# Turning the second norm in 32x32 blocks on VectorE and through DRAM, and taking the router's logits half a block later

## The chip, the cores and the metric

One core of one Trainium2 chip runs the kernel. The metric is device time in microseconds (us), the median of several runs of the whole program; lower is better. TensorE (PE in the profile) multiplies matrices and turns tiles against an identity, VectorE (DVE), ScalarE (ACT) and GpSimd (POOL) do the elementwise work, and SyncE (SP) issues every transfer between DRAM and the on-chip memory SBUF. TensorE writes its results into the banks of PSUM.

## The reference, cut to what matters

A graph attention layer over 3327 nodes of width 256, padded here to 3328, then a routed feed-forward layer:

```python
x = x + attention(layernorm(x), adj)      # masked softmax over all nodes, q = h Wq.T, k = h Wk.T, v = h Wv.T
xhat = layernorm(x)                       # the "second norm"
logits = xhat @ router_w.T                # 64 experts
probs, idx = top_k(softmax(logits), 2)    # each expert keeps its first 256 picks
y = gelu(xhat @ w1.T + b1) @ w2.T + b2    # one shared pair of weights
out = x + y * (sum of the token's gates that were kept)
```

## The kernel before

All products keep near-fp32 accuracy: each operand is split into a high part (rounded by ScalarE with a Copy) and a low part (the rest, a subtraction), and three products are added, high by high, high by low, low by high (`split_product`, lines 630 to 632).

The attention runs in 13 halves, `b` = 0 to 12, of `UNITS` = 13 steps `u` each, so step number `s` = 13 b + u and `ALL` = 169. Two halves (even, odd) make up one block of 512 queries; each half takes half of the keys. The last half, 12 (`WIDE`), holds the last 256 queries against all keys. In step `s` TensorE makes the scores of one key tile (`scores(s)`), VectorE masks them (`mask`, line 1208) and keeps a running maximum (`keep_max`, lines 1288 and 1294). At the end of a half the maximum over its rows is formed by a chain on VectorE and ScalarE: `turn_max`, `quarter_max`, `gather_max`, `join_max`, `spread_max`. Only then can the scores of that half be shifted (`shift`, line 1358 on VectorE, line 562 on GpSimd), exponentiated twice by ScalarE (`exps`, lines 1009 and 1010: high part, then the full value), and their low part taken by GpSimd (`probs_lo`, line 567, tile pT_lo). This follows 14 steps behind the scores. TensorE multiplies by the values (`values`) 16 steps behind the scores. So the first probabilities of a half are shifted in step 1 of the next half and are used by TensorE in step 3 of it, behind `scores` of that step.

Each engine works through its own list in program order: every engine's `step(s)` writes down what that engine does in step `s`, and semaphores hold an instruction back until its operands are there. An engine that waits holds up all that stands behind it in its list.

The second part of the layer is spread over the same halves. Half `b` finishes group `c` = b - 3, that is 256 tokens (`group_in`): attention output at steps 5 and 7, `residual` and `moments` on VectorE, `second_norm` on GpSimd and `normalise` on ScalarE at step 8 (tile xhat: tokens on partitions). Then xhat is turned so that features lie on partitions: `turn_xhat` on TensorE at step 10 makes four 128x128 turns into the PSUM bank route_ps (half of the tile qr_ps), `router_hi` on ScalarE and `router_lo` on VectorE split it at step 11 into r_sb, `logits` on TensorE multiplies it with the router's weights at step 12, and `take_logits` on VectorE reads the logits in the same step. `store_xhatT` writes the turned and split norm to DRAM, from where the feed-forward loads it. Groups 0 to 9 go this way in halves 3 to 12; groups 10 to 12 are turned later, beside the feed-forward. `route` spreads the choice of experts for three groups over three halves in small VectorE instructions.

Behind the scores (steps 169 and on) the feed-forward begins: `hidden(0, p)` is woven between the last `values`, and after them TensorE does `hidden` and `output` for 13 groups without a break in its list. The function bodies below are those that the change touches; the lines that set the order on TensorE in one step are:

```python
if s < ALL:
    scores(s)
...
if u == 10 and g is not None and b < HALVES:
    turn_xhat(g)
if u == 12 and g is not None and b < HALVES:
    logits(g)
...
if s == ALL + 3:
    hidden(0, 1)
...
if s >= DEPTH and not boundary:
    values(s - DEPTH)
```

Of the kernel before, what the change touches and what calls it, by code (L numbers as in the profile page):

```python
# [6 lines left out]
ALU = mybir.AluOpType  # L7
# [20 lines left out]
def build(nc, x, edges, Wq, Wk, WvT, router_wT, w1T_in, b1, w2T_in, b2, out):  # L28
# [28 lines left out]
    with ExitStack() as ctx:  # L57
# [32 lines left out]
        r_sb = sb("r_sb", [P, 2 * KC * B], F32R)  # L90
        x1 = sb("x1", [P, 2, 2, D], F32)
        xhat = sb("xhat", [P, 2, D], F32)
        ident = sb("ident", [P, P], F32)
        before = sb("before", [P, P], BF16)
        ones = sb("ones", [P, P], BF16)
# [32 lines left out]
        o_wide = [s[:].rearrange("p (k q) -> p k q", k=KC) for s in (r_sb, oT_lo)]  # L128
        o_sum = o_sb[:].rearrange("p (k q) -> p k q", k=KC)
        o_narrow = [oT_lo[:, at:at + KC * B].rearrange("p (k q) -> p k q", k=KC) for at in (KC * B, 0)]  # L130
        rT_hi, rT_lo = (r_sb[:, i * KC * B:(i + 1) * KC * B].rearrange("p (k b) -> p k b", k=KC) for i in range(2))


        X_SLOT = (0, 1, 2, 3, 4, 5, 7, 9, 11, 13, 15)
# [37 lines left out]


        x1_out = nc.dram_tensor("x1_out", [GROUPS_OF_QUERIES, P, 2 * D], F32)
        xhatT_out = [nc.dram_tensor(f"xhatT_out{i}", [GROUPS_OF_QUERIES, P, KC * B], F32) for i in range(2)]


# [29 lines left out]
        edges_in = [sem(f"edges_in{i}") for i in range(3)]  # L207
        x1_in = [sem(f"x1_in{i}") for i in range(2)]
        x1_stored = [sem(f"x1_stored{i}") for i in range(2)]
        xhatT_stored = sem("xhatT_stored")  # L210
        xhatT_in = [sem(f"xhatT_in{i}") for i in range(2)]
        final_in = [sem(f"final_in{i}") for i in range(GROUPS_OF_QUERIES)]
# [151 lines left out]
        def _(sp):  # L364
# [45 lines left out]

            def store_xhatT(c):
                sp.wait_ge(router_split, c + 1)
                for half, part in zip(xhatT_out, (rT_hi, rT_lo)):
                    sp.dma_start(half[c], part.bitcast(F32).rearrange("p k b -> p (k b)")).then_inc(xhatT_stored, 16)

            def load_xhatT(b):
                at = (b + 1) % 2
# [15 lines left out]
            for b in range(HALVES):  # L433
                if b == 2:
                    sp.wait_ge(xn_split, UNITS)
                    sp.dma_start(wv_nat, WvT.rearrange("(k p) d -> p k d", p=P)).then_inc(wv_in, 16)
                    sp.dma_start(wv_row, WvT[D - 1:D].broadcast_to([P, D])).then_inc(wv_in, 16)
                    load_residual(1)
                if b == 3:
                    load_residual(0)  # L440
                c = group_in(b)
                if b < HALVES - 1:
                    load_edges(b + 1, 0)
                else:
# [12 lines left out]
                if c is not None:  # L457
                    store_xhatT(c)
                if b < HALVES - 1:
                    load_edges(b + 1, 2)  # L460
                else:
                    load_w1(3)
# [13 lines left out]

            for p in range(FP):
                load_w2(p)
            store_x1(10)
            load_xhatT(1)  # L480
            store_x1(11)
# [26 lines left out]
        def _(pool):  # L508
# [44 lines left out]
            def sums_lo(blk):  # L553
                at_least(pool, attn_ready, 4 * blk)
                for k in range(KC):
                    pool.wait_ge(o_hi_out, KC * blk + k + 1)
                    g.tensor_tensor(o_wide[1][:, k], o_sum[:, k], o_wide[0][:, k], ALU.subtract).then_inc(o_split, 1)

            def shift(h):
                c, u = divmod(h, UNITS)  # L560
                pool.wait_ge(shift_copied, c + 1)
                g.tensor_tensor(slot(h), slot(h), shift_sb[:], ALU.subtract).then_inc(pool_shifted, 1)  # L562
# [22 lines left out]
            def step(s):  # L585
                b, u = divmod(s, UNITS)
                if s in (3, 7, 11):
                    group_norm(2 + s // 4)
                if u == 3 and b % 2 == 1 and 3 <= b < HALVES:
                    sums_lo((b - 3) // 2)  # L590
                if u == 8 and group_in(b) is not None:
                    second_norm(group_in(b))
                ahead = s - SHIFT_AT + 1
                if 0 <= ahead < ALL and ahead % UNITS in pool_shifts(ahead // UNITS):
                    shift(ahead)
                h = s - SHIFT_AT
# [31 lines left out]
        def _(pe):  # L628
# [164 lines left out]

            def logits(c):
                pe.wait_ge(router_split, c + 1)
                for t in range(2):
                    toks = slice(t * P, (t + 1) * P)
                    for k in range(KC):
                        pe.matmul(route_ps[:, t * 2 * E:(t + 1) * 2 * E], rT_hi[:, k, toks], rwT[:, k],
                                  start=(k == 0), stop=False)  # L800
                        mm = pe.matmul(route_ps[:, t * 2 * E:t * 2 * E + E], rT_lo[:, k, toks], rwT[:, k, 0:E],
                                       start=False, stop=(k == KC - 1))
                mm.then_inc(logits_ready, 1)

            def ranks(i):

                start, end = BATCHES[i]
                n = end - start
                pe.wait_ge(picks_ready, i + 1)
                pe.wait_ge(logits_taken, 12 if i == 2 else min(PAIRS * i + PAIRS + 2, GROUPS_OF_QUERIES))  # L810
# [41 lines left out]
            def step(s):  # L852
# [22 lines left out]
                    queries(b, 0)  # L875
                if b % 2 == 1 and 3 <= b < WIDE - 1 and u == 12:
                    queries(b, 1)
                if u == 10 and g is not None and b < HALVES:
                    turn_xhat(g)
                if u == 12 and g is not None and b < HALVES:  # L880
                    logits(g)
                if u == 12 and b == HALVES:
                    turn_xhat(g)
                if s == ALL + 3:
# [67 lines left out]
        def _(act):  # L952
# [70 lines left out]

            def sums_hi(blk):

                at_least(act, xhatT_stored, 32 * 2 * blk)
                at_least(act, logits_ready, 2 * blk)
                for k in range(KC):
                    act.wait_ge(attn_freed, KC * (2 * blk + 1) + k + 1)
                    copy(o_wide[0][:, k], o_sum[:, k]).then_inc(o_hi_out, 1)  # L1030
# [13 lines left out]
                                 scale=rstd2[:, t:t + 1]).then_inc(xhat_ready, 1)  # L1044

            def router_hi(c):
                act.wait_ge(xhat_turned, c + 1)
                at_least(act, xhatT_stored, 32 * c)
                at_least(act, logits_ready, c)
                copy(rT_hi, rT_ps).then_inc(router_hi_out, 1)  # L1050

            def router_exps(i):
                start, end = BATCHES[i]
# [4 lines left out]
            def step(s):  # L1058
# [32 lines left out]
                    copy(wv_hi[:, :, 0:D], wv_nat).then_inc(wv_hi_out, 1)  # L1091
                if group_in(b) is not None and u == (8 if b < HALVES else 10):
                    normalise(group_in(b))
                if u == 11 and group_in(b) is not None and b < HALVES:
                    router_hi(group_in(b))
                i, at = batch_in(b)
                if u == 7 and i is not None and at == 0:
                    router_exps(i)
# [54 lines left out]
        def _(dve):  # L1153
# [218 lines left out]
            def moments(c):  # L1372
# [9 lines left out]
                dve.wait_ge(finish_seq, 7 * c + 7)  # L1382
                v.tensor_scalar(var_eps[:], meanvar2[:, :, 1], EPS, None, ALU.add).then_inc(var2_ready, 1)

            def router_lo(c):
                dve.wait_ge(router_hi_out, c + 1)
                lo(rT_lo, rT_ps, rT_hi).then_inc(router_split, 1)

            def take_logits(c):
                i, at = divmod(c, PAIRS)  # L1390
# [123 lines left out]
            def route(i, at, u):  # L1514
                if at == 0:
                    if u == 1:
                        route_best(i)
                    if u == 6:
                        route_shift(i)
# [3 lines left out]
                        route_order(i)  # L1523
                    if u == 10:
                        route_first(i)
                    if u == 11:
                        route_rest(i)
                if at == 1:
                    if u == 1:
# [21 lines left out]
            def step(s):  # L1551
# [70 lines left out]
                    probs_lo(h - 1)  # L1622
                if u == 3 and b == HALVES:
                    sums_lo((b - 3) // 2)
                if u == 11 and c is not None and b < HALVES:
                    router_lo(c)
                if u == 12 and c is not None and b < HALVES:
                    take_logits(c)
                if s == UNITS - 1:
                    prep_lo(pair)  # L1630
                if s == 6:
# [4 lines left out]
                    quarter_max(b)  # L1636
                i, at = batch_in(b)
                if i is not None and b < HALVES:
                    route(i, at, u)

            for s in range(ALL + SHIFT_AT):
                step(s)
# [35 lines left out]
            for b in range(GROUPS_OF_QUERIES):  # L1678
                for p in range(FP):
                    hidden_lo(b, p)  # L1680
                if b > 0:
                    result(b - 1)
                if b == 0:
                    route_ties2(2)
                    route_order2(2)
                    route_second(2)
# [91 lines left out]
```

## Time and profile before

| | us |
|---|---|
| median of 3 runs | 694.63 (694.55 to 694.84) |
| the profiled execution, its own time | 694.25 |
| span of its instructions | 692.5 |
| TensorE busy in it | 685.5 |
| VectorE, ScalarE, GpSimd busy | 530.1, 350.5, 338.4 |
| scores and attention, halves 0 to 12 | about 14 to 518 of the span |
| feed-forward | about 540 to 692 of the span |

The span runs from the first to the last instruction; the time of a run has 1.75 us more around it. A row of a timeline gives the start (us from the start of the span), the duration, the engine, the line of the kernel, the operation, and the tile written and those read; a bracket at its end tells how long the engine stood idle before it and whose work ended that. Matmuls overlap: the row gives each its own duration of about 0.4 us, and the distance from start to start is what one costs.

### The profile page before, as it was taken

What the parts mean: (1) busy time and instruction counts of PE and PEld (TensorE: products, weight loads), DVE (VectorE), ACT (ScalarE), POOL (GpSimd) and SP (SyncE); (2) the same over time, 40 slices, a digit from 0 to 9 for tenths busy, and PEclk for the clock granted to TensorE, in tenths of its full rate; (3) what the DMA queues carried; (4) which work ended last, traced back from release to release, by engine and by line L of the source; (5) the groups of instructions that cost most, each with busy time, mean ns of one, the idle gap of its engine ahead of it and who ended that gap; (6) DMA issues with size and microseconds to landing.
All of it is one profiled execution on the core that took longest, in us unless ns stands there. A gap on an engine that the chain in (4) does not pass through costs nothing.

```text
span 692.5 us, 11358 instructions
## 1 busy us (share of the span) xinstructions
PE 685.5 (99%) x3987; PEld 596.6 (86%) x3987; DVE 530.1 (77%) x1003; ACT 350.5 (51%) x684; POOL 338.4 (49%) x304
## 2 busy tenths in 40 slices
PE   8999999999999999999999999999989999999998
PEld 5788888888888888888888888888979999999998
DVE  5997868868786888879788988889888653574745
ACT  4666445354444454444543444443557854555562
POOL 4659494845667374754847566673864400000000
PEclk9999999999999999999999999999999999999999
DMA  8101111120201111120112102012042723222211
GB/s 275 46 19 34 54 35 30 58 70 19 77 21 61 47 35 61 35 91 19 33 46 66 62 19 78 20 61 77 29 140 69 271 88 103 67 95 74 67 42 47
DMA packets 32073, 45.70 MB, mean 66 GB/s; under 512 B 3984, under 2 KB 17040, under 8 KB 32016
## 3 DMA queue, kind: packets, MB, share of 16 engines
q1 hardware_dynamic: 32016, 44.97, 20.3%
q8 instruction: 32, 0.52, 0.3%
q14 instruction: 25, 0.20, 0.1%
HBM read 31.33 MB, written 13.63 MB: 65 GB/s over the span
## 4 chain that ended last, share of the span: by engine, by line
PE 94%; POOL 2%; DVE 2%; issue 1%; ACT 0%; DVEq 0%; POOLq 0%
PE score_ps L630 13%; PE score_ps L632 13%; PE score_ps L631 13%; PE attn_ps L740 9%; PE attn_ps L741 9%; PE attn_ps L745 9%; PE attn_ps L630 5%; PE attn_ps L631 5%; PE attn_ps L632 5%; POOL pT_lo L567 1%; PE max_ps L630 1%; PE max_ps L632 1%; PE max_ps L631 1%; PE shift_ps L641 1%; PE qr_ps L779 1%
## 5 line engine op out<-in xcount | busy, mean ns | idle before, releaser
L567 POOL TENSOR_TENSOR pT_lo<-ring,pT_hi 128x512 fp32r<-128x512 f32 x163 | 212.8, 1310 | 179.3 <-ACT ring L1010 174.2
L1009 ACT ACTIVATE pT_hi<-ring 128x512 fp32r<-128x512 f32 x169 | 106.3, 629 | 216.0 <-DVE ring L1358 194.8
L1208 DVE SCALAR_TENSOR_TENSOR ring<-edges_sb,score_ps 128x512 f32<-128x512 uint8 x169 | 115.4, 683 | 72.9 <-PE score_ps L632 66.2
L630 PE MATMUL score_ps<-qT_hi,xnT_hi 128*128 128x512 f32 (+1 forms) x470 | 167.4, 356 | 1.0 <-DVE qT_lo L1157 0.5
L632 PE MATMUL score_ps<-qT_hi,xnT_lo 128*128 128x512 f32 (+1 forms) x470 | 165.8, 353 | 0.0
L631 PE MATMUL score_ps<-qT_lo,xnT_hi 128*128 128x512 f32 (+1 forms) x470 | 165.5, 352 | 0.0
L740 PE MATMUL attn_ps<-pT_hi,xn_hi 128*128 128x512 f32 (+1 forms) x310 | 117.3, 383 | 0.0
L741 PE MATMUL attn_ps<-pT_hi,xn_lo 128*128 128x512 f32 (+1 forms) x310 | 115.3, 377 | 0.0
L1010 ACT ACTIVATE ring<-ring 128x512 f32<-128x512 f32 x169 | 104.1, 616 | 0.0
L630 PEld LDWEIGHTS score_ps<-qT_hi,xnT_hi 128*128 128x128 f32 x470 | 88.3, 188 | 14.6 <-issue 1.1
L632 PEld LDWEIGHTS score_ps<-qT_hi,xnT_lo 128*128 128x128 f32 x470 | 88.2, 188 | 13.4
L631 PEld LDWEIGHTS score_ps<-qT_lo,xnT_hi 128*128 128x128 f32 x470 | 88.3, 188 | 12.8
L1294 DVE TENSOR_TENSOR max_ps<-ring,max_ps 128x512 f32<-128x512 f32 x136 | 94.1, 692 | 3.1
L745 PE MATMUL attn_ps<-pT_lo,xn_hi 128*128 128x512 f32 (+1 forms) x310 | 89.2, 375 | 0.0
L1358 DVE TENSOR_TENSOR ring<-ring,shift_ps 128x512 f32<-128x512 f32 x121 | 81.6, 679 | 0.2
L740 PEld LDWEIGHTS attn_ps<-pT_hi,xn_hi 128*128 128x128 f32 x310 | 58.3, 188 | 9.3
L741 PEld LDWEIGHTS attn_ps<-pT_hi,xn_lo 128*128 128x128 f32 x310 | 58.3, 188 | 9.2
L745 PEld LDWEIGHTS attn_ps<-pT_lo,xn_hi 128*128 128x128 f32 x310 | 55.9, 188 | 11.3
L1157 DVE TENSOR_TENSOR xn_lo<-edges_sb,xn_hi 128x512 fp32r<-128x512 f32 x39 | 27.1, 696 | 49.9 <-ACT xn_hi L956 49.8
L562 POOL TENSOR_TENSOR ring<-ring,shift_sb 128x512 f32<-128x512 f32 x48 | 62.4, 1300 | 0.0
L630 PE MATMUL attn_ps<-xnT_hi,xn_hi 128*128 128x256 f32 x192 | 54.1, 282 | 0.0
L631 PE MATMUL attn_ps<-xnT_lo,xn_hi 128*128 128x256 f32 x192 | 53.5, 279 | 0.0
(215 smaller groups left out, 1135.1 us busy)
## 6 DMA issues: line engine op xcount, KB each, us to landing
edges_sb<-in_edges SPq DMA_DIRECT2D x26, 256.0 KB, 2.7
xhatT_out<-r_sb SPq DMA_DIRECT2D x26, 256.0 KB, 2.4
edges_sb<-in_edges SPq DMA_DIRECT2D x13, 320.0 KB, 2.9
x<-in_x SPq DMA_DIRECT2D x13, 256.0 KB, 2.8
x_out<-x SPq DMA_DIRECT2D x13, 256.0 KB, 2.0
qT_hi<-xhatT_out SPq DMA_DIRECT2D x13, 256.0 KB, 2.8
qT_lo<-xhatT_out SPq DMA_DIRECT2D x13, 256.0 KB, 3.2
ring<-x_out SPq DMA_DIRECT2D x13, 256.0 KB, 5.8
```

The costliest lines, as they stand in the source:

```text
L567: g.tensor_tensor(pT_lo[:, h % 3], slot(h), pT_hi[:, h % 3], ALU.subtract).then_inc(probs_split, 1)
L630: pe.matmul(out_ps, lhs[0], rhs[0], start=start, stop=False)
L631: pe.matmul(out_ps, lhs[0], rhs[1], start=False, stop=False)
L632: return pe.matmul(out_ps, lhs[1], rhs[0], start=False, stop=stop)
L740: pe.matmul(attn_ps[k][:, 0:n], xn_hi[:, m, chans[k]], high, start=(h == 0), stop=False)
L741: pe.matmul(attn_ps[k][:, 0:n], xn_lo[:, m, chans[k]], high, start=False, stop=False)
L745: mm = pe.matmul(attn_ps[k][:, 0:n], xn_hi[:, m, chans[k]], pT_lo[:, h % 3, probs[i]], start=False, stop=False)
L1009: a.activation(pT_hi[:, h % 3], slot(h), ACT.Exp, scale=1 / TINY).then_inc(exp_hi_out, 1)
L1010: a.activation(slot(h), slot(h), ACT.Exp, scale=1 / TINY).then_inc(exp_out, 1)
L1208: v.scalar_tensor_tensor(out=slot(s), in0=edges_here, scalar=1.0, in1=score_ps[s % 2][:], op0=ALU.subtract, op1=ALU.add).then_inc(masked, 1)
L1294: v.tensor_tensor(max_ps[:], slot(s), so_far, ALU.max).then_inc(max_seq, 1)
L1358: v.tensor_tensor(slot(h), slot(h), shift_ps[:], ALU.subtract).then_inc(shifted, 1)
```

## The change

For groups 0 to 9 (`BY_BLOCKS`) the turn leaves TensorE. VectorE turns each 32x32 block of xhat within its 32 partitions and writes it to a new tile xT_sb at step 10 (`turn_xhat`, one transpose instruction of 128x512). SyncE stores xT_sb to DRAM and, when that has landed, loads it back in four transfers of 32 partitions each, which bring the blocks to their partitions (`move_xT`, where `store_xhatT` stood). In the next half ScalarE makes the high part at step 1, behind that step's exponentials; GpSimd, no longer VectorE, makes the low part at step 2; TensorE makes the logits at step 3, ahead of that step's `values`; VectorE takes them at step 3. The split norm lies in new tiles rq_hi and rq_lo, and `store_xhatT(b - 4)` stands at the head of SyncE's list for half `b`. Since logits come later, `route_best` moves from step 1 to step 5 of its half, and for the third batch `route_rest` moves from the last half to the first round of the feed-forward. Groups 10 to 12 stay as they were.

```diff
+        xT_sb = sb("xT_sb", [P, KC * B], F32)
+        rq_hi = sb("rq_hi", [P, KC * B], F32R)
+        rq_lo = sb("rq_lo", [P, KC * B], F32R)
...
+        rT_last = [r_sb[:, i * KC * B:(i + 1) * KC * B].rearrange("p (k b) -> p k b", k=KC) for i in range(2)]
+        rT_first = [s[:].rearrange("p (k b) -> p k b", k=KC) for s in (rq_hi, rq_lo)]
+        BY_BLOCKS = HALVES - 3
+
+        def by_tokens(t):
+
+            return t.rearrange("p k (t g i) -> p k t g i", t=2, g=4)
+
+        xT_moved = xT_sb[:].rearrange("p (g k t i) -> p k t g i", g=4, k=KC, t=2)
...
+            def move_xT(c):
+
+                sp.wait_ge(xhat_turned, c + 1)
+                sp.dma_start(xT_out[c].rearrange("m p x -> p m x"), xT_sb[:].rearrange("p (m x) -> p m x", m=4)) \
+                    .then_inc(xT_stored, 16)
+                sp.wait_ge(xT_stored, 16 * (c + 1))
+                for m in range(4):
+                    sp.dma_start(xT_sb[32 * m:32 * m + 32].rearrange("j (g x) -> j g x", g=4),
+                                 xT_out[c, m].rearrange("(g j) x -> j g x", g=4)).then_inc(xT_in, 16)
...
+                if b > 3:
+                    store_xhatT(b - 4)
...
                 if c is not None:
-                    store_xhatT(c)
+                    move_xT(c)
...
+            def router_lo(c):
+                pool.wait_ge(router_hi_out, c + 1)
+                g.tensor_tensor(by_tokens(rT(c)[1]), xT_moved, by_tokens(rT(c)[0]), ALU.subtract) \
+                    .then_inc(router_split, 1)
...
+                if u == 2 and 4 <= b <= HALVES:
+                    router_lo(b - 4)
...
             def logits(c):
                 pe.wait_ge(router_split, c + 1)
+                if c < BY_BLOCKS:
+                    pe.wait_ge(attn_taken, 4 * (c // 2) + 4)
+                    at_least(pe, logits_taken, c)
+                    at_least(pe, ranks_taken, (c - PAIRS - 1) // PAIRS + 1)
...
-                if u == 10 and g is not None and b < HALVES:
-                    turn_xhat(g)
-                if u == 12 and g is not None and b < HALVES:
-                    logits(g)
+                if u == 3 and 4 <= b <= HALVES:
+                    logits(b - 4)
...
             def router_hi(c):
-                act.wait_ge(xhat_turned, c + 1)
                 at_least(act, xhatT_stored, 32 * c)
                 at_least(act, logits_ready, c)
-                copy(rT_hi, rT_ps).then_inc(router_hi_out, 1)
+                if c < BY_BLOCKS:
+                    act.wait_ge(xT_in, 64 * (c + 1))
+                    copy(by_tokens(rT(c)[0]), xT_moved).then_inc(router_hi_out, 1)
...
-                if u == 11 and group_in(b) is not None and b < HALVES:
-                    router_hi(group_in(b))
+                if u == 1 and 4 <= b <= HALVES:
+                    router_hi(b - 4)
...
+            def turn_xhat(c):
+
+                dve.wait_ge(xhat_ready, 2 * c + 2)
+                at_least(dve, router_split, c)
+                v.transpose(xT_sb[:].rearrange("p (m k t i) -> p t k m i", m=4, k=KC, t=2),
+                            xhat[:].rearrange("p t (k m i) -> p t k m i", k=KC, m=4)).then_inc(xhat_turned, 1)
...
-                    if u == 1:
+                    if u == 5:
                         route_best(i)
...
-                    if u == 11:
+                    if u == 11 and b < WIDE:
                         route_rest(i)
...
-                if u == 11 and c is not None and b < HALVES:
-                    router_lo(c)
-                if u == 12 and c is not None and b < HALVES:
-                    take_logits(c)
+                if u == 10 and c is not None and b < HALVES:
+                    turn_xhat(c)
+                if u == 3 and 4 <= b <= HALVES:
+                    take_logits(b - 4)
...
                 if b == 0:
+                    route_rest(2)
                     route_ties2(2)
```

## Rows read from the trace of the kernel before

**Rows 1.** The page: busy time of each engine, and the chain that ended last by engine.
```profile
PE 685.5 (99%) x3987; PEld 596.6 (86%) x3987; DVE 530.1 (77%) x1003; ACT 350.5 (51%) x684; POOL 338.4 (49%) x304
...
PE 94%; POOL 2%; DVE 2%; issue 1%; ACT 0%; DVEq 0%; POOLq 0%
```
**Rows 2.** Timeline of PE around the turn of half 3.
```profile
142.72 0.60 PE L791 MATMUL qr_ps<-ident,xhat 128*128 128x128 f32 x4
143.07 0.48 PE L740 MATMUL attn_ps<-pT_hi,xn_hi 128*128 128x512 f32 x1
143.39 0.40 PE L741 MATMUL attn_ps<-pT_hi,xn_lo 128*128 128x512 f32 x1
143.62 0.39 PE L740 MATMUL attn_ps<-pT_hi,xn_hi 128*128 128x512 f32 x1
```
**Rows 3.** Timeline of PE around the logits at the end of half 4.
```profile
187.13 0.22 PE L799 MATMUL qr_ps<-rwT,r_sb 128*128 128x128 f32 x1
...
187.94 0.47 PE L740 MATMUL attn_ps<-pT_hi,xn_hi 128*128 128x512 f32 x1
188.25 0.39 PE L741 MATMUL attn_ps<-pT_hi,xn_lo 128*128 128x512 f32 x1
```
**Rows 4.** Timeline of POOL: first pT_lo used in half 5, and in half 12.
```profile
196.46 1.30 POOL L567 TENSOR_TENSOR pT_lo<-ring,pT_hi 128x512 fp32r<-128x512 f32 x1 [1.56 <-ACT ring L1010]
...
479.91 1.30 POOL L567 TENSOR_TENSOR pT_lo<-ring,pT_hi 128x512 fp32r<-128x512 f32 x1 [2.27 <-ACT ring L1010]
```
**Rows 5.** Timeline of PE: behind step 3's scores in half 5; their last in half 12.
```profile
199.01 0.39 PE L630 MATMUL attn_ps<-pT_hi,xn_hi 128*128 128x512 f32 x1
...
481.65 0.28 PE L632 MATMUL score_ps<-qT_hi,xnT_lo 128*128 128x256 f32 x1
```
**Rows 6.** Timeline of DVE at the end of half 4.
```profile
184.68 0.69 DVE L1208 SCALAR_TENSOR_TENSOR ring<-edges_sb,score_ps 128x512 f32<-128x512 uint8 x1 [1.31 <-PE score_ps L632]
...
189.23 0.42 DVE L1393 TENSOR_REDUCE logits_sb<-qr_ps 128x128 f32<-128x256 f32 x1
189.56 0.72 DVE L1324 STREAM_TRANSPOSE max_ps<-block_max 128x512 f32<-128x512 f32 x1
```
**Rows 7.** Groups of instructions by line and shape: count, busy us, mean ns, idle before.
```profile
L567 POOL TENSOR_TENSOR pT_lo<-ring,pT_hi 128x512 fp32r<-128x512 f32 x163 | 212.8, 1310 | 179.3 <-ACT ring L1010 174.2 <-PE attn_ps L745 4.9
L1157 DVE TENSOR_TENSOR r_sb<-qr_ps,r_sb 128x512 fp32r<-128x512 f32 x13 | 8.9, 684 | 0.9 <-ACT r_sb L956 0.9
```
**Rows 8.** Timeline of DVE at the end of half 12.
```profile
506.98 1.60 DVE L1443 SCALAR_TENSOR_TENSOR rest<-first,logits_sb 128x384 f32<-128x384 f32 x1
...
509.09 0.68 DVE L1208 SCALAR_TENSOR_TENSOR ring<-edges_sb,score_ps 128x512 f32<-128x512 uint8 x1
```
**Rows 9.** Timeline of POOL behind half 12.
```profile
508.12 1.63 POOL L611 TENSOR_TENSOR xnT_lo<-edges_sb,xnT_hi 128x512 fp32r<-128x512 f32 x1
...
517.86 1.28 POOL L567 TENSOR_TENSOR pT_lo<-ring,pT_hi 128x512 fp32r<-128x512 f32 x1 [2.12 <-ACT ring L1010]
```
**Rows 10.** Timeline of PE behind half 12: last scores, hidden(0, 1), the value product after it.
```profile
507.44 0.28 PE L632 MATMUL score_ps<-qT_hi,xnT_lo 128*128 128x256 f32 x1
...
516.02 0.28 PE L630 MATMUL score_ps<-qT_hi,xnT_hi 128*128 128x256 f32 x1
...
517.31 0.28 PE L632 MATMUL score_ps<-qT_hi,xnT_lo 128*128 128x256 f32 x1
519.19 0.38 PE L630 MATMUL attn_ps<-pT_hi,xn_hi 128*128 128x256 f32 x1 [1.60 <-POOL pT_lo L567]
```
**Rows 11.** DMA issues by line: count, KB each, median us to landing.
```profile
xhatT_out<-r_sb SPq DMA_DIRECT2D x26, 256.0 KB, 2.4
...
qT_hi<-xhatT_out SPq DMA_DIRECT2D x13, 256.0 KB, 2.8
```
**Rows 12.** Stretches: busy us (count) of PE, PEld, DVE, ACT, POOL, PEclk, DMA, GB/s.
```profile
545.00:598.00 53.00, 53.00 (x467) 52.85 (x466) 27.99 (x58) 29.13 (x63) 3.42 (x4) 1.00 0.33 114
...
514.00:520.00 6.00, 4.04 (x26) 3.41 (x26) 5.74 (x12) 3.44 (x8) 3.02 (x3) 1.00 0.41 131
```

More of the change, by code:

```diff
@@ L130, in build, with rT @@
         o_narrow = [oT_lo[:, at:at + KC * B].rearrange("p (k q) -> p k q", k=KC) for at in (KC * B, 0)]
-        rT_hi, rT_lo = (r_sb[:, i * KC * B:(i + 1) * KC * B].rearrange("p (k b) -> p k b", k=KC) for i in range(2))
+        rT_last = [r_sb[:, i * KC * B:(i + 1) * KC * B].rearrange("p (k b) -> p k b", k=KC) for i in range(2)]
[4 more added lines that the diff above has]
+        xT_moved = xT_sb[:].rearrange("p (g k t i) -> p k t g i", g=4, k=KC, t=2)
+        def rT(c):
+            return rT_first if c < BY_BLOCKS else rT_last
         X_SLOT = (0, 1, 2, 3, 4, 5, 7, 9, 11, 13, 15)
@@ L174, in build @@
         x1_out = nc.dram_tensor("x1_out", [GROUPS_OF_QUERIES, P, 2 * D], F32)
+        xT_out = nc.dram_tensor("xT_out", [BY_BLOCKS, 4, P, P], F32)
         xhatT_out = [nc.dram_tensor(f"xhatT_out{i}", [GROUPS_OF_QUERIES, P, KC * B], F32) for i in range(2)]
@@ L209, in build @@
         x1_stored = [sem(f"x1_stored{i}") for i in range(2)]
+        xT_stored = sem("xT_stored")
+        xT_in = sem("xT_in")
         xhatT_stored = sem("xhatT_stored")
@@ L412, in store_xhatT @@
                 sp.wait_ge(router_split, c + 1)
-                for half, part in zip(xhatT_out, (rT_hi, rT_lo)):
+                for half, part in zip(xhatT_out, rT(c)):
                     sp.dma_start(half[c], part.bitcast(F32).rearrange("p k b -> p (k b)")).then_inc(xhatT_stored, 16)
+            def move_xT(c):
[6 more added lines that the diff above has]
+                                 xT_out[c, m].rearrange("(g j) x -> j g x", g=4)).then_inc(xT_in, 16)
             def load_xhatT(b):
@@ L478, in _ @@
                 load_w2(p)
+            store_xhatT(9)
             store_x1(10)
@@ L795, in logits @@
                 pe.wait_ge(router_split, c + 1)
+                if c < BY_BLOCKS:
+                    pe.wait_ge(attn_taken, 4 * (c // 2) + 4)
+                    at_least(pe, logits_taken, c)
+                    at_least(pe, ranks_taken, (c - PAIRS - 1) // PAIRS + 1)
+                rT_hi, rT_lo = rT(c)
                 for t in range(2):
@@ L809, in ranks @@
                 pe.wait_ge(picks_ready, i + 1)
-                pe.wait_ge(logits_taken, 12 if i == 2 else min(PAIRS * i + PAIRS + 2, GROUPS_OF_QUERIES))
+                pe.wait_ge(logits_taken, 12 if i == 2 else min(PAIRS * i + PAIRS + (1 if i < 2 else 2), GROUPS_OF_QUERIES))
                 if i == 2:
@@ L1024, in sums_hi @@
             def sums_hi(blk):
-                at_least(act, xhatT_stored, 32 * 2 * blk)
-                at_least(act, logits_ready, 2 * blk)
+                at_least(act, attn_ready, 4 * blk)
                 for k in range(KC):
@@ L1046, in router_hi @@
             def router_hi(c):
-                act.wait_ge(xhat_turned, c + 1)
                 at_least(act, xhatT_stored, 32 * c)
                 at_least(act, logits_ready, c)
-                copy(rT_hi, rT_ps).then_inc(router_hi_out, 1)
+                if c < BY_BLOCKS:
+                    act.wait_ge(xT_in, 64 * (c + 1))
+                    copy(by_tokens(rT(c)[0]), xT_moved).then_inc(router_hi_out, 1)
+                else:
+                    act.wait_ge(xhat_turned, c + 1)
+                    copy(rT(c)[0], rT_ps).then_inc(router_hi_out, 1)
             def router_exps(i):
@@ L1383, in moments @@
                 v.tensor_scalar(var_eps[:], meanvar2[:, :, 1], EPS, None, ALU.add).then_inc(var2_ready, 1)
+            def turn_xhat(c):
[3 more added lines that the diff above has]
+                            xhat[:].rearrange("p t (k m i) -> p t k m i", k=KC, m=4)).then_inc(xhat_turned, 1)
             def router_lo(c):
                 dve.wait_ge(router_hi_out, c + 1)
-                lo(rT_lo, rT_ps, rT_hi).then_inc(router_split, 1)
+                lo(rT(c)[1], rT_ps, rT(c)[0]).then_inc(router_split, 1)
             def take_logits(c):
@@ L1512, in gate, with route @@
                 v.tensor_tensor(gates[:, start:end], best[:, 4, 0:n], best[:, 5, 0:n], ALU.mult).then_inc(gates_ready, 1)
-            def route(i, at, u):
+            def route(i, at, b, u):
                 if at == 0:
-                    if u == 1:
+                    if u == 5:
                         route_best(i)
@@ L1638, in step @@
                 if i is not None and b < HALVES:
-                    route(i, at, u)
+                    route(i, at, b, u)
             for s in range(ALL + SHIFT_AT):
```

## The prediction

> **What bounds the kernel now.** I read the page first. TensorE is busy 99% of the span and makes 94% of the chain that ended last [rows 1], so time is won only by taking work from TensorE's list or lost by making it wait. The next view is TensorE's timeline: from half 3 to the end of half 12 one matmul starts 0.23 us behind the other without a gap, and the view of waits names, apart from the start of the kernel, only one place with waits worth telling, just behind half 12, where the values wait for pT_lo, at most 1.60 us [rows 10]. So outside that place every engine is ahead of TensorE, and the question is by how much. Third, therefore, I followed the chain at the end of a half through the timelines of VectorE, ScalarE and GpSimd, from the mask of step 12 to the first pT_lo of that half. It ends at 197.76 in half 5 [rows 4], and TensorE comes for it, behind the scores of step 3, at 199.01 [rows 5]. That slack of 1.25 us is all there is at this point of a half, and the change hangs new work on it.
>
> **What leaves TensorE.** Without the four turns the value product that starts at 143.07 would start at 142.72, and the next 0.23 later, at 142.95; it starts at 143.39 [rows 2]. One group's turns cost 0.44 us, less than their 0.60 of busy time as matmuls overlap. Ten groups give 4.4 us, nine of them (halves 3 to 11) 3.96.
>
> **What moves on TensorE.** The logits take 187.13 to 187.94, and the first matmul behind them runs on to the next in 0.31 where 0.23 is usual [rows 2, 3]: 0.89 us. They are not saved, but they leave the stretch between the scores of step 12 and step 3 of the next half. TensorE therefore comes to step 3 0.89 us earlier than now, counted from the scores of step 12, from which the maximum's chain starts.
>
> **What the logits now wait for.** At step 3 TensorE's list reads scores, logits, values. The logits wait for router_lo on GpSimd. That stands in GpSimd's list behind the pT_lo of step 1, which is the very first pT_lo of the half (the one above), though its own operands are there long before. ScalarE's router_hi stands behind the exponentials of that pT_lo, but is shorter than the pT_lo beside which it runs, so it isn't on the chain. The chain itself becomes shorter by what VectorE loses in step 12: take_logits, 0.33 from its start to the next [rows 6].
>
> Price of router_lo: GpSimd has no such row with runs of 32 elements. Its contiguous subtraction of 128x512 takes 1.31 (mean of 163) [rows 7], its slowest of that size 1.63 [rows 9]; a lower end under 1.30 is excluded by those 163. I take 1.31, the mean over all, and keep 1.63 for the range. From the end of a pT_lo to the matmul that waited for it are 0.05 us (517.86 + 1.28 to 519.19) [rows 9, 10].
>
> For half 5: router_lo ends at 197.76 - 0.33 + 1.31 = 198.74, the logits start at 198.79; TensorE is there at 199.01 - 0.89 = 198.12. It waits 0.67 us. In general the wait is 1.92 minus the present slack. Half 12: pT_lo ends at 481.21 [rows 4], the scores of step 3 at 481.77 (last start and 0.12) [rows 5], slack 0.56, wait 1.36. The same two rows of the other seven halves give a slack of 1.16, 1.16, 1.18, 1.35, 1.24, 0.95 and 1.34 (halves 4, 6, 7, 8, 9, 10, 11), so waits of 0.76, 0.76, 0.74, 0.57, 0.68, 0.97 and 0.58. All nine: 7.1 us of new waits, against 3.96 saved.
>
> The page "GPSIMD Engine Reference" of the Trainium skill, section "When to use GPSIMD", sends two-input elementwise work to VectorE, as GpSimd is about 2 times slower at it. The trace agrees: the same subtraction took 684 ns on VectorE [rows 7] against 1310. By VectorE's row each of ten waits would be 0.63 us shorter and the sum below 6.3 us less, 693.0; as the change is written the sum goes by GpSimd's.
>
> **Behind half 12.** Here TensorE already waits, so what counts is when the values of step 172 start (519.19 now). The chain is earlier: the last scores start their last matmul at 507.44 [rows 10], the mask of step 168 starts only at 509.09, since route_rest (506.98, 1.60 and more) keeps VectorE [rows 8]. With route_rest gone and the turn 0.44 gone from TensorE the mask can start at about 507.4 (507.44 less 0.44, the matmul's own 0.28 and an estimate of 0.1 for the signal), 1.7 earlier; take_logits gives 0.33 more. So this pT_lo ends not at 519.14 but at about 517.15. But now router_lo of group 9 follows it (518.46), then at 518.51 the logits (0.81), then hidden(0, 1), which stands behind them in the list and takes 1.41 (516.02 to 517.31 and 0.12) [rows 10]; now it runs during the wait. The values start at about 520.75: 1.56 us later than now, the tenth turn counted. TensorE's list has no gap from there to the end, so nothing of it comes back.
>
> **What I cost at nothing, and its cover.** VectorE's transpose: its row of the same size takes 0.72 [rows 6]; it takes the place of a subtraction of 0.68 and falls ahead of the mask of step 11, where VectorE idles 1.31 (from 183.37 to 184.68 in half 4) [rows 6]. Were that gone, up to 0.7 a half. The transfers: store 2.4, four loads of 2.8 [rows 11] and four issues of some 0.4, about 7 us, from step 10 to step 1 of the next half, where router_hi asks for them, some 12 us in half 5 (from 183.37 + 0.72 to the pT_lo at 196.46) [rows 4, 6]. 5 us must be lost before ScalarE waits; behind it in its list stand exponentials, so each us beyond would be a us. SyncE waits in move_xT for the store; behind it stands the third part of the edges, which waits for the mask of step 12 anyway. store_xhatT at the head of a half waits until step 2; behind it stand edges that wait for the mask of step 4. Behind router_lo on GpSimd stand the next pT_lo, for which GpSimd now idles longer than 1.3. take_logits in step 3 stands on VectorE behind a mask that starts later than the logits end. route_best at step 5 and route_rest (1.1 alone) in the feed-forward fall where VectorE is busy 28 us of 53 [rows 12].
>
> **The sum.** -3.96 + 7.1 + 1.56 = +4.7 us. On the profiled execution, 694.25 (a span of 692.5 and 1.75 around it), that is 698.95; the median of the runs lies 0.38 above that execution, so I say 699.3, 0.7% slower.
>
> **Rivals.** *The logits find their operands ready* (faster). Place: step 3 of nine halves. If the chain came 0.7 to 1.4 us sooner or TensorE later, only the 3.96 and the last place remain: 694.63 - 3.96 + 1.56 = 692.2, or 690.2 with that place free too. It decides where the nine waits sum to less than 2.4. For it speaks that VectorE loses work in steps 11 and 12; against it that the chain was counted from its own rows with that loss taken off. 9%. *Gain and waits cancel*: the nine waits near 0.27 each give 694.6. It needs a router_lo of 0.9, which no row has. 5%. *Much dearer*: runs of 32 double router_lo (ten times 1.3: 712), or the transfers take over 12 us and ScalarE waits for them, 2 us late in nine halves being 717. No row shows transfers this slow in the halves. 6% for all above 704. *The clock*: the granted clock is 1.00 throughout, also where TensorE is busy 4.04 of 6 us [rows 12]; the new wait ahead of the last logits is some 4 us, longer than any in this trace. Should it fall to 1.2 GHz for as long as it waited, that is 2 us more, 701.3, in my range. "TensorE: Matmul & The Clock Gate" of the Trainium skill, Part 1, says that an idle array falls back to 1.2 GHz; no run here shows it. I give that 10%, within the main case.
>
> **How the numbers follow.** The waits behind router_lo hold 80% (the clock's 10% in it). With 1.63 for router_lo ten times 0.32 is added: 702.5; a start 0.1 later behind GpSimd, as the first matmul after a wait may need its weights, adds 1: 703.5. Downward, a chain 0.2 shorter at ten places gives 697.3, and 0.3 shorter 696.3. The range 696 to 703.5 leaves out the two cheaper rivals (14%) and the dear one (6%). A change under 0.2% (1.4 us) can't be told from none here: faster 0.10, same 0.06, slower 0.84.
>
> **What the profile after will show if this is right.** TensorE's busy time about 4 us less, and idle time of some 0.6 to 0.8 ahead of the logits of nine halves (about 1.4 in half 12), given to router_lo on GpSimd, and some 4 us ahead of the last. router_lo at 1.3 us each, straight behind a pT_lo; no ScalarE wait for a transfer. Wrong it would be if GpSimd finished router_lo ahead of that point, if VectorE's chain became shorter by more than 0.33, or if waits there were made up for by a stretch where TensorE waits today that I haven't seen.

## The result, and the profile after

| | before | after |
|---|---|---|
| median of 5 runs, us | 694.63 (693.28 to 694.86) | 702.25 (701.09 to 702.56) |
| profiled execution: time, span | 694.25, 692.5 | 702.25, 700.1 |

The changed kernel takes 1.0112 times as long, 95% interval 1.0101 to 1.0123: slower, as forecast, and 2.95 us beyond the forecast of 699.3, inside the range. The page after, against [rows 1]:

```profile
PE 686.1 (98%) x3947; PEld 594.9 (85%) x3947; DVE 532.8 (76%) x1003; ACT 350.7 (50%) x684; POOL 351.9 (50%) x314
...
PE 83%; DVE 8%; issue 4%; POOL 2%; ACT 2%; DVEq 0%; ACTq 0%; POOLq 0%
...
PEclk9999999999999999999999999999989999999999
```

The forty turns are gone (3987 matmuls before, 3947 now), yet TensorE's busy time is up by 0.6 us where some 4 us less were expected. Fewer instructions that take longer point to the clock, and the row PEclk has one slice below 9. Next the view of waits of the changed kernel (us in total, times, longest):

```profile
PE qr_ps L842 <- POOL rq_lo L592: 8.7, 8, 3.9
PEld qr_ps L842 <- POOL rq_lo L592: 12.4, 10, 4.4
```

L842 is the first product of `logits`, L592 is `router_lo`: a new wait for one instruction, one of its times 3.9 us long. GpSimd's timeline shows why it is late, in half 4, in half 8, and behind half 12 (the line at 265.35 is for later):

```profile
159.12 1.31 POOL L603 TENSOR_TENSOR pT_lo<-ring,pT_hi 128x512 fp32r<-128x512 f32 x1 [2.26 <-ACT ring L1051]
160.38 1.28 POOL L592 TENSOR_TENSOR rq_lo<-xT_sb,rq_hi 128x512 fp32r<-128x512 f32 x1
...
265.35 2.82 POOL L603 TENSOR_TENSOR pT_lo<-ring,pT_hi 128x512 fp32r<-128x512 f32 x2 [0.59 <-ACT ring L1051]
...
322.37 1.30 POOL L592 TENSOR_TENSOR rq_lo<-xT_sb,rq_hi 128x512 fp32r<-128x512 f32 x1
...
519.25 1.27 POOL L603 TENSOR_TENSOR pT_lo<-ring,pT_hi 128x512 fp32r<-128x512 f32 x1 [1.82 <-ACT ring L1051]
520.49 1.26 POOL L592 TENSOR_TENSOR rq_lo<-xT_sb,rq_hi 128x512 fp32r<-128x512 f32 x1
```

router_lo has no idle time ahead of it: it starts as the pT_lo before it ends, and GpSimd had idled 2.26 and 1.82 us ahead of that pT_lo. TensorE's timeline at the same places, against [rows 5, 10]:

```profile
160.79 0.39 PE L670 MATMUL score_ps<-qT_hi,xnT_lo 128*128 128x512 f32 x1
161.71 0.33 PE L842 MATMUL qr_ps<-rwT,rq_hi 128*128 128x128 f32 x1 [0.53 <-POOL rq_lo L592]
...
162.63 0.48 PE L668 MATMUL attn_ps<-pT_hi,xn_hi 128*128 128x512 f32 x1
...
517.48 0.40 PE L670 MATMUL attn_ps<-pT_hi,xn_lo 128*128 128x512 f32 x1
...
521.80 0.48 PE L842 MATMUL qr_ps<-rwT,rq_hi 128*128 128x128 f32 x1 [3.92 <-POOL rq_lo L592]
...
523.53 0.56 PE L668 MATMUL score_ps<-qT_hi,xnT_hi 128*128 128x256 f32 x1
...
526.24 0.41 PE L668 MATMUL attn_ps<-pT_hi,xn_hi 128*128 128x256 f32 x1
...
528.10 0.28 PE L668 MATMUL attn_ps<-pT_hi,xn_hi 128*128 128x256 f32 x1
```

Behind half 12 the logits wait 3.92 us, and what follows is slow: the logits take 1.73 us (521.80 to 523.53) where 0.81 is usual [rows 3], hidden(0, 1) 2.71 where 1.41 is usual [rows 10]. The stretches name the reason (columns as in [rows 12]; the column behind POOL is the granted clock):

```profile
515.00:520.00 5.00, 2.85 (x12) 1.68 (x10) 4.34 (x10) 2.39 (x7) 3.18 (x3) 1.00 0.75 239
520.00:522.00 2.00, 0.20 (x1) 0.20 (x2) 1.62 (x2) 2.00 (x5) 1.75 (x2) 0.79 0.00 0
522.00:524.00 2.00, 2.00 (x10) 2.00 (x11) 1.74 (x4) 1.33 (x3) 1.11 (x1) 0.50 0.69 253
...
526.00:528.00 2.00, 2.00 (x12) 2.00 (x11) 0.00 (x0) 0.00 (x0) 0.00 (x0) 0.50 0.00 0
528.00:530.00 2.00, 2.00 (x19) 2.00 (x19) 0.00 (x0) 1.01 (x2) 0.00 (x0) 1.00 0.01 4
```

The clock fell while TensorE stood idle, at about 521.2, and was at 0.50, the level of 1.2 GHz, until about 528.0. The column of busy time hides it: TensorE is 2.00 of 2.00 busy there, with 10 to 12 matmuls where 19 fit at full clock.

**Where the 7.6 us of span went.** I compared the start of each step's scores in the two traces. The start of the kernel gives +0.25 (not the change's); ten turns take off 0.42 to 0.47 each, 4.4; small shifts add 0.36; the nine waits add 6.7. So step 11 of half 12 starts 2.91 later. In the last place the values of step 172 would have started, at full clock, at 521.80 + 0.81 + 1.41 = 524.02, 1.92 more than those 2.91 behind the 519.19 of before [rows 10]. The clock adds 2.22 up to 526.24, and 0.8 in the nine products up to 528.10 (1.86 where the two runs with the wait filled, below, take 1.01 and 1.06): 3.0 us in all. What follows gives 0.2 back, less than the runs scatter.

### The profile page after: what moved, and what is told of

Read it like the earlier page. It is cut to its first block, busy times and chain, and to the rows that moved or that the text cites. A ratio compares the mean times of both kernels' runs of the same rounds, so it can differ in the third digit from the quotient of the medians.

```text
span 700.1 us, 11348 instructions
## 1 busy us (share of the span) xinstructions
PE 686.1 (98%) x3947; PEld 594.9 (85%) x3947; DVE 532.8 (76%) x1003; ACT 350.7 (50%) x684; POOL 351.9 (50%) x314
## 4 chain that ended last, share of the span: by engine, by line
PE 83%; DVE 8%; issue 4%; POOL 2%; ACT 2%; DVEq 0%; ACTq 0%; POOLq 0%
PE score_ps L668 11%; PE score_ps L670 11%; PE score_ps L669 11%; PE attn_ps L778 8%; PE attn_ps L779 8%; PE attn_ps L783 8%; PE attn_ps L668 5%; PE attn_ps L669 4%; PE attn_ps L670 4%; DVE ring L1252 2%; POOL rq_lo L592 1%; DVE ring L1402 1%; PE qr_ps L842 1%; PE shift_ps L679 1%; PE max_ps L668 1%
## 5 line engine op out<-in xcount | busy, mean ns | idle before, releaser
L778 PE MATMUL attn_ps<-pT_hi,xn_hi 128*128 128x512 f32 (+1 forms) x310 | 115.7, 378 | 0.0
```

Source lines behind the costliest of these rows:

```text
L778: pe.matmul(attn_ps[k][:, 0:n], xn_hi[:, m, chans[k]], high, start=(h == 0), stop=False)
```

## The experiments

Theory: TensorE waits at nine places only because router_lo is queued on GpSimd behind the first pT_lo of the half, and the tenth such wait brings the clock down, which costs 3 us on top. Rivals: the clock falls there for another reason; the waits are a late chain and would move to the next instruction. Each ratio is to the kernel before, measured beside it; differences in us are to the changed kernel's 702.25 where no other run is named.

**The last logits behind the values.** Of group 9 alone:

```diff
-                if u == 3 and 4 <= b <= HALVES:
+                if u == 3 and 4 <= b < HALVES:
                     logits(b - 4)
...
                 if s >= DEPTH and not boundary:
                     values(s - DEPTH)
+                if u == 3 and b == HALVES:
+                    logits(b - 4)
...
-                if u == 3 and 4 <= b <= HALVES:
+                if u == (3 if b < HALVES else 4) and 4 <= b <= HALVES:
                     take_logits(b - 4)
```

> Only the last place is changed: in step 172 TensorE's list reads hidden(0, 1), values, logits of group 9 (take_logits one step later). Theory (the 3.92 us wait ahead of the last logits brings TensorE's clock down, and the work behind it runs at 1.2 GHz until 528): hidden(0, 1) runs to 519.3, the values wait only for pT_lo (520.52 + 0.05, a wait of 1.3 us, less than the 1.60 of the kernel before, where the clock stayed at 1.00), run 0.93, the logits start at 521.8 behind router_lo and end at 522.6, where the changed kernel has 528.1: 5.5 us less, 696.7, granted clock 1.00 throughout. Rival (the clock falls there whatever TensorE waits for, as it does behind half 12 with the new order of transfers and splits): the clock is still at 0.50 behind 520, only the order gains, some 2.4 us, 699.8.

Measured 697.2 (696.9 to 698.17), ratio 1.0046 (1.0032 to 1.0060): 5.05 under the changed kernel, with 5.5 expected of the theory and 2.4 of the rival. TensorE at the place, then the stretches:

```profile
520.86 0.39 PE L668 MATMUL attn_ps<-pT_hi,xn_hi 128*128 128x256 f32 x1 [1.36 <-POOL pT_lo L603]
```

```profile
520.00:522.00 2.00, 1.14 (x9) 1.15 (x10) 1.61 (x3) 2.00 (x5) 2.00 (x2) 1.00 0.00 1
522.00:524.00 2.00, 2.00 (x20) 2.00 (x19) 2.00 (x4) 1.60 (x4) 0.89 (x2) 1.00 0.40 139
```

The wait is now for pT_lo, 1.36 us, and the clock stays up in this trace (one of the five executions has a mean clock of 0.998, the others 1.000). The nine waits in the halves stay, as they should.

**The wait filled.** To part the clock from the order, 14 products of ones, whose results the logits overwrite, were put into that wait:

```diff
-                pe.wait_ge(router_split, c + 1)
...
+                if c == BY_BLOCKS - 1:
+                    for i in range(14):
+                        pe.matmul(route_ps, ones[:], ones[:].unsqueeze(1).to_broadcast([P, W // P, P]), start=True, stop=True)
+                pe.wait_ge(router_split, c + 1)
```

> The changed kernel, with 14 products of ones (128x512, about 0.22 us each, some 3.1 us, written into the bank that the logits overwrite) ahead of the wait for router_lo at the last logits alone. Nothing comes earlier; TensorE only works in most of the 3.92 us in which it stood idle. Theory: the granted clock stays at 1.00 from 520 to 528, and the 6.15 us between the logits and the next step take half as long: 3.1 us less, 699.1. Rival (the clock falls for another reason than the idle time): 702.2, the clock at 0.50 as before.

Measured 700.5 (698.94 to 700.94, 4 runs), ratio 1.0088 (1.0074 to 1.0102). The profiled execution, 698.94:

```profile
517.93 3.20 PE L839 MATMUL qr_ps<-ones 128*128 128x512 bf16 x14
522.01 0.33 PE L845 MATMUL qr_ps<-rwT,rq_hi 128*128 128x128 f32 x1 [0.88 <-POOL rq_lo L592]
...
524.38 0.28 PE L668 MATMUL attn_ps<-pT_hi,xn_hi 128*128 128x256 f32 x1
```

The logits start no earlier (522.01 for 521.80), the values 1.86 earlier, with the clock at 1.00. In the trace the theory holds; but the median gained only 1.75, and two of the four executions show a mean clock of 0.998 and 0.997 (a third took 700.31 at 1.000, so scatter has a part in it). So it was run again with 17 products, the changed kernel beside it:

> As the run with the wait filled, with 17 products of ones and not 14 (3.20 us for 14 there, so 3.9 for 17, about the whole wait); that run's executions spread over 2 us with mean clocks of 0.997 to 1.000. Theory (what time TensorE still idled there let the clock fall in some executions): every execution has a mean clock of 1.000 and the time is 3.0 us under the changed kernel's, run beside it on the same chip. Rival (filling the wait is worth 1.7 us, as the medians of the shorter filling said, and the rest of the difference is another cost): 1.7 us under it.

> The changed kernel itself, for the comparison on one chip: 702.2, mean clock 0.995.

Measured 699.48 (698.87 to 701.09), ratio 1.0074 (1.0062 to 1.0087), and 702.41 (701.61 to 702.99), ratio 1.0109 (1.0094 to 1.0125): 2.93 us between the medians, and 3.1 us in the two profiled executions between the last scores and about 550 of the span. Four of the five executions have a mean clock of 1.000, one 0.998, where all of the changed kernel's have 0.995; that one shows a dip can still come. The same stretch with 17 products, then in the changed kernel run beside it:

```profile
522.00:524.00 2.00, 1.74 (x13) 1.23 (x12) 2.00 (x3) 2.00 (x5) 0.87 (x2) 1.00 0.16 59
524.00:526.00 2.00, 2.00 (x19) 2.00 (x19) 2.00 (x4) 0.39 (x1) 2.00 (x2) 1.00 0.55 207
```

```profile
522.00:524.00 2.00, 2.00 (x9) 2.00 (x10) 1.75 (x4) 1.49 (x3) 0.95 (x1) 0.50 0.66 238
524.00:526.00 2.00, 2.00 (x11) 2.00 (x11) 1.52 (x3) 0.00 (x0) 2.00 (x2) 0.50 0.11 37
```

More work on TensorE, and the kernel is 3 us faster. That the clock is the price is shown.

**The logits a step later.** In halves 4 to 12, the last place untouched:

```diff
-                if u == 3 and 4 <= b <= HALVES:
+                if u == (4 if b < HALVES else 3) and 4 <= b <= HALVES:
                     logits(b - 4)
...
-                if u == 3 and 4 <= b <= HALVES:
+                if u == (4 if b < HALVES else 3) and 4 <= b <= HALVES:
                     take_logits(b - 4)
```

> Only the nine places in halves 4 to 12 are changed: logits and take_logits stand in step 4, not 3; the last place stays in step 3 of half 13. Theory (TensorE waits only because router_lo stands behind the first pT_lo; the values of step 3 themselves would find their pT_lo ready): router_lo has ended before TensorE comes to step 4, the nine waits (6.7 us in the changed kernel's trace) are gone, 695.5, the 3.92 us wait and the clock at 0.50 behind half 12 unchanged. Rival (the whole chain of a half got later, and TensorE would wait for pT_lo, or in step 5 for take_logits, in any case): the wait changes its name and the time stays within 1 us of 702.2.

Measured 697.2 (696.45 to 697.72), ratio 1.0044 (1.0031 to 1.0056). The nine waits are gone, but 5.05 us were gained, not 6.7. VectorE and TensorE in step 5 of half 7:

```profile
283.37 0.42 DVE L1444 TENSOR_REDUCE logits_sb<-qr_ps 128x128 f32<-128x256 f32 x1
```

```profile
284.05 0.36 PE L817 MATMUL qr_ps<-wv_hi,r_sb 128*128 128x258 f32 x1 [0.64 <-DVE logits_sb L1444]
```

The attention output of step 5 writes the bank that take_logits must have read, and in halves 5, 7 and 9 VectorE comes to take_logits late: one keep_max there runs beside router_lo and takes 1.07, 1.59 and 1.07 us, where 0.69 is usual (half 7 below). TensorE loses 0.36, 0.88 and 0.31 in step 5 of these halves: 1.55. In step 3 of half 12 the values wait 0.54 us more, for VectorE's sums.

```profile
276.64 1.28 POOL L592 TENSOR_TENSOR rq_lo<-xT_sb,rq_hi 128x512 fp32r<-128x512 f32 x1
276.89 1.59 DVE L1338 TENSOR_TENSOR max_ps<-ring,block_max 128x512 f32<-128x512 f32 x1
```

These rows leave 4.6 of the 6.7; the rest of the profiled difference, 0.45, lies at the start of the kernel, ahead of the edit. The theory holds for the place, and the rival for a part: the wait moved behind another reader.

**Both edits.**

> Both edits: logits of halves 4 to 12 in step 4, the last ones behind the values of step 172. Theory: 702.25 - 6.7 - 5.5 = 690.0, under the kernel before by 4.6 us: what the turns cost there and a little of the wait behind half 12. If the rival of the first edit holds 693.1; if that of the second holds 696.7.

Measured 692.58 (691.83 to 693.29, 8 runs), ratio 0.9976 (0.9966 to 0.9986). The two gains nearly add, to 9.7 of 10.1; the expected 690.0 missed the waits of step 5 and the 0.5 us in step 3 of half 12, where the values wait for VectorE's sums:

```profile
PE qr_ps L817 <- DVE logits_sb L1446: 0.7, 1, 0.7
...
PE attn_ps L668 <- DVE o_sb L1282: 0.5, 1, 0.5
```

**The split a step earlier.** Instead of moving the consumer, the producers go ahead of the pT_lo:

```diff
-                if u == 2 and 4 <= b <= HALVES:
+                if u == 1 and 4 <= b <= HALVES:
                     router_lo(b - 4)
...
-                if u == 1 and 4 <= b <= HALVES:
+                if u == 0 and 4 <= b <= HALVES:
                     router_hi(b - 4)
```

> The logits stay in step 3 (all ten); router_hi goes from step 1 to step 0 of ScalarE's list and router_lo from step 2 to step 1 of GpSimd's, where it stands ahead of the first pT_lo of the half and not behind it. Theory (the nine waits are the queue on GpSimd alone, its operands lie there long before): router_lo ends ahead of that pT_lo, in the 1.5 to 2.3 us in which GpSimd idles there, and the 6.7 us of waits are gone; in half 13 router_lo ends at about 518.8, the wait ahead of the last logits shrinks from 3.92 to about 0.9, the clock stays at 1.00, and the values of step 172 run some 6.2 us earlier: 702.25 - 6.7 - 6.2 = 689.4. Rival (the operand is late: ScalarE waits at step 0 for the transfers, with the exponentials of the half behind it, or GpSimd's pT_lo comes later by router_lo's 1.28): the waits move to the values of step 3, and nine of some 0.5 to 1.3 us remain, 694 to 700.

Measured 689.66 (689.28 to 690.03), ratio 0.9932 (0.9919 to 0.9946). GpSimd at step 1 of half 5, then all of TensorE's waits for router_lo:

```profile
192.90 1.30 POOL L603 TENSOR_TENSOR pT_lo<-ring,pT_hi 128x512 fp32r<-128x512 f32 x1 [1.98 <-ACT ring L1051]
194.16 1.30 POOL L592 TENSOR_TENSOR rq_lo<-xT_sb,rq_hi 128x512 fp32r<-128x512 f32 x1
195.75 1.30 POOL L603 TENSOR_TENSOR pT_lo<-ring,pT_hi 128x512 fp32r<-128x512 f32 x1 [0.29 <-ACT ring L1051]
```

```profile
PE qr_ps L842 <- POOL rq_lo L592: 0.8, 1, 0.8
```

router_lo fits into GpSimd's idle time, the pT_lo behind it is not delayed (it still waits 0.29 us for ScalarE), the nine waits are zero, and the operand was never late. The queue alone made them. The keep_max of halves 5, 7 and 9 takes 0.69 in this run, as it no longer runs beside router_lo, and step 5 loses nothing.

**The same, with hidden(0, 1) ahead of the last logits.**

```diff
-                if u == 3 and 4 <= b <= HALVES:
+                if u == 3 and 4 <= b < HALVES:
                     logits(b - 4)
...
                 if s == ALL + 3:
                     hidden(0, 1)
+                    logits(9)
```

> As the run with the split a step earlier, and in step 172 the last logits stand behind hidden(0, 1), ahead of the values. Theory: hidden(0, 1) fills TensorE's list from 517.9 to 519.3, the logits follow to 520.1 without a wait, the values wait about 0.5 us for their pT_lo (520.52 + 0.05), where without this edit they start behind logits and hidden(0, 1) at about 521.0: 0.45 us less than that run, 688.9. Rival (the logits' place in that step is worth nothing once the clock stays up, as TensorE is short of nothing behind it): the same time as that run within 0.2.

Measured 688.96 (688.1 to 689.35), ratio 0.9921 (0.9908 to 0.9933), by its median the fastest kernel of this case: 13.3 us under the changed one, 5.4 under the one before. The 0.7 us to the run above is near the expected 0.45, but as large as the scatter of either. One wait is left at the place:

```profile
513.17 0.39 PE L668 MATMUL attn_ps<-pT_hi,xn_hi 128*128 128x256 f32 x1 [0.49 <-POOL pT_lo L603]
```

**The kernel before with route_rest moved alone.**

```diff
...
-                    if u == 11:
+                    if u == 11 and b < WIDE:
                         route_rest(i)
...
                 if b == 0:
+                    route_rest(2)
                     route_ties2(2)
```

> The kernel before with one part of the change alone: route_rest of the third batch stands in the first round of the feed-forward, and not between the masks of steps 167 and 168. Theory (route_rest, 1.60 and more on VectorE, starts the last maximum's chain late): the mask of step 168 starts at about 507.8, as soon as its scores are there, and not at 509.09; pT_lo of step 172 and the values behind it come 1.3 us earlier, the 1.60 us wait shrinks to about 0.3: 692.9 where the kernel before is at 694.2. Rival (the chain is bound elsewhere, by ScalarE or GpSimd with their splits of w1 there): the wait stays, 694.2.

Measured 692.82 (692.34 to 693.96, 11 runs), ratio 0.9982 (0.9973 to 0.9990). VectorE, then TensorE:

```profile
507.76 0.69 DVE L1208 SCALAR_TENSOR_TENSOR ring<-edges_sb,score_ps 128x512 f32<-128x512 uint8 x1 [0.72 <-PE score_ps L632]
```

```profile
517.88 0.39 PE L630 MATMUL attn_ps<-pT_hi,xn_hi 128*128 128x256 f32 x1 [1.01 <-POOL pT_lo L567]
```

The mask starts 1.33 earlier than in [rows 8] and waits for TensorE's scores now, the values 1.31 earlier than in [rows 10]. This part of the change is a gain of 1.5 us by itself.

## Why the prediction came out as it did

**The failed step is the price of the clock.** The prediction put the wait ahead of the last logits at some 4 us (3.92 measured) and saw that it was longer than any in the trace before, but left the clock out of the sum, gave its fall 10%, and priced it at 2 us, "for as long as it waited". The clock fell within the wait, and TensorE then worked at 1.2 GHz for 6.2 us, from 521.80 to about 528.0, not for 3.92. That cost 3.0: the profile and two runs agree (2.93 between medians). With that in the sum the forecast would have been 702.3. That the measured time lies inside the range all the same is partly luck: the upper end came from a router_lo of 1.63 and a start 0.1 later behind it, and router_lo took 1.28, with the logits 0.05 behind it. The row it was weighed by, TensorE busy 4.04 of 6 us at a clock of 1.00 [rows 12], had no idle stretch longer than 1.60 us [rows 10], and so could not speak for one of four. "TensorE: Matmul & The Clock Gate" of the Trainium skill, Part 1, says that an idle array falls back to 1.2 GHz; the trace now agrees, at 0.50 from about 521.2 on, and waits of 1.60, 1.36 and 0.88 us left the clock at 1.00.

**The nine waits** were forecast at 7.1 us and measured at 6.7:

| half | 4 | 5 | 6 | 7 | 8 | 9 | 10 | 11 | 12 | sum |
|---|---|---|---|---|---|---|---|---|---|---|
| forecast | 0.76 | 0.67 | 0.76 | 0.74 | 0.57 | 0.68 | 0.97 | 0.58 | 1.36 | 7.1 |
| measured | 0.82 | 0.71 | 0.82 | 1.32 | 0.09 | 0.70 | 0.82 | 0.09 | 1.33 | 6.7 |

(Measured is by how much step 3 grew, less 0.89 for the logits.) Six of nine are within 0.15. Halves 8 and 11 are about 0.5 shorter and half 7 about 0.6 longer, and these errors cancel in part. VectorE shows both, first of the kernel before, then of the changed one:

```profile
266.43 0.55 DVE L1443 SCALAR_TENSOR_TENSOR rest<-first,logits_sb 128x384 f32<-128x384 f32 x1
...
317.27 0.69 DVE L1208 SCALAR_TENSOR_TENSOR ring<-edges_sb,score_ps 128x512 f32<-128x512 uint8 x1 [0.57 <-PE score_ps L632]
```

```profile
266.98 1.61 DVE L1494 SCALAR_TENSOR_TENSOR rest<-first,logits_sb 128x384 f32<-128x384 f32 x1
...
318.56 0.69 DVE L1252 SCALAR_TENSOR_TENSOR ring<-edges_sb,score_ps 128x512 f32<-128x512 uint8 x1
...
510.76 0.69 DVE L1252 SCALAR_TENSOR_TENSOR ring<-edges_sb,score_ps 128x512 f32<-128x512 uint8 x1 [1.32 <-PE score_ps L670]
```

Half 8 (line at 317.27): the mask of step 1 waited for TensorE's scores, as TensorE makes the ranks in step 0 of that half. There the chain runs through TensorE, so it gained from the logits that left TensorE (in the changed kernel the mask waits for nothing), not only the 0.33 that VectorE lost. "The chain itself becomes shorter by 0.33" was read off half 5 and taken for all nine; half 11 has ranks too. Half 7 (lines at 266): see below.

**Right by the rows:** a turn is worth 0.42 to 0.47 (0.44 forecast); router_lo takes 1.28 (1.31), its runs of 32 elements cost nothing, and it lies straight behind pT_lo; no ScalarE wait for a transfer appears; the order behind half 12 costs 1.92 (2.0 with the tenth turn counted apart); the chain there comes 1.31 earlier by route_rest alone, 1.75 with the turn's 0.44, for the 1.7 forecast. The mask of step 168, which route_rest held up before [rows 8], now waits 1.32 us for TensorE (last line above). Two readings were off without harm: that "a lower end under 1.30 is excluded" was read off a mean, and [rows 9] have one of 1.28; and nine waits of 0.27, where the sum has 0.79 on average, need a router_lo of about 0.8, not 0.9.

**Costed at nothing:** the transpose's 0.70 ahead of the mask of step 11 was said to be covered by VectorE's idle time. That holds where the mask waits for scores; in half 6, a half with a routing step, that mask waited 0.84 us before and waits for nothing after, so the cover was used up. There route_rest comes 0.55 later than before and GpSimd's two pT_lo 1.49 later, and now they overlap. What VectorE loses beside GpSimd stood in no term of the sum (last section).

## What to carry to other kernels

In front of an engine that is always busy, a moved instruction is priced by where it stands in its producer's queue: moving two small instructions one step ahead turned 1.1% slower into 0.7% faster with the same work. A wait on TensorE longer than any that the trace showed at full clock had a second price here, for the work that followed at 1.2 GHz; such a price belongs in the sum and not among the rivals. If a wait can't be avoided, put work of the list into it that needs nothing new, as hidden(0, 1) here.

## What the runs showed of the hardware

The clock, once down, stayed down longer than TensorE had waited: 3.92 us idle, then 6.2 us of unbroken work at 1.2 GHz. The same 3.92 us were followed by 5.5 us of such work in the run with the logits a step later, and by 6.8 in the changed kernel run again.

A VectorE instruction with two inputs in SBUF took longer beside GpSimd. route_rest's first instruction took 0.55 at the end of half 6 before, when GpSimd's last pT_lo had ended (at 266.42), and 1.61 after, when it started at 266.98 while the second of the two pT_lo of the line at 265.35 ran until 268.17: the 1.19 left of it, and 0.42 more. The 1.60 of [rows 8] is the same: a pT_lo of GpSimd ran from 506.89 to 508.17 there, 1.19 beyond its start. The mask, which reads one input from PSUM, took its usual 0.69 at 510.76, beside a pT_lo that ran from 510.50. The keep_max at 276.89 with the logits a step later had 1.03 us of router_lo left beside it and took 1.59; with the split a step earlier, and GpSimd idle there, it took 0.69. "SBUF — State Buffer" of the Trainium skill, section "Who interferes with whom", says that VectorE with two SBUF inputs and a GpSimd instruction that reads SBUF exclude each other for a whole instruction; these rows agree. At the end of half 6 the longer route_rest put the mask of step 12 some 0.6 us later against the scores, which is the size of the miss in half 7's wait; that it is the cause is read from these rows, as no run here removed it by itself.
